# Two GNN layers in front of a slice attention: projections as three fp16 products, rows turned by DMA

## What was changed

The rows to be projected are split into a high and a low fp16 half (ScalarE writes the high ones, VectorE or GpSimd the low ones), and a DMA on SyncE's queue turns both halves from one SBUF buffer into another; TensorE's transposes and the copy out of PSUM behind them are gone. W_proj and W_r are scaled by 64 and split the same way on the chip, those of layer 2 by way of a scratch in DRAM. Each product by W_proj and W_r becomes three fp16 products, high by high, high by low and low by high; the scale is undone where PSUM is read. The product by W_l stays fp32. Within layer 1, the projection of a tile now lies at source 9 of the tile after, and the product by W_l at source 17. The y halves of the last five tiles are written straight into the table, once its last reader in layer 1 is done, instead of by the scratch (they are stored there too), and the last tile's projection stands behind the first 32 products of layer 2's sums.

```diff
-    TURN_AT, PROJECT_AT, WL_AT = 14, 18, 23
-    LAST_AT = [8, 12, 16, 21]
+    HALVES_AT, PROJECT_AT, WL_AT = 14, 9, 17
+    UNIT = 64.0
+    UNDO = 1 / UNIT, 1 / UNIT ** 2
+    TERMS = (0, 0), (0, 1), (1, 0)
+    LOWS_BY_POOL = [n for n in range(T) if n >= 11 and n not in (20, 21)]
...
+    w2_dram = nc.dram_tensor("w2_scratch", (2, P, 2, KC, C), F16, kind="Internal").ap()
...
-        wp = sb("wp", [P, KC, C])
-        wr = sb("wr", [P, KC, C])
+        wp = sb("wp", [P, 2, KC, C], F16)
+        wr = sb("wr", [P, 2, KC, C], F16)
...
-        hT = r.take([P, 2, KC, TN])
+        hT = r.take([P, 2, 2 * KC, P], F16)
+        halves = r.take([P, 2, 2 * C], F16)
         xpT = r.take([P, 2, KC, TN])
         xr_o = r.take([TN, 2, C])
-        y_half = r.take([TN, 2, 2 * C], F16)
+        y_half = xr_o[:, 1, :].bitcast(F16)
...
+        PIECES = (0, 8), (8, 16), (16, EARLIER)
...
+            def turn(k, n, par):
+                sp.wait_ge(lows_ready, T * k + n + 1)
+                if n >= 2:
+                    sp.wait_ge(xr_done[k], n - 1)
+                sp.dma_start_transpose(hT[:, par], halves[:, par]).then_inc(hT_in[par], 16)
...
+            def load_turn_store(i, par):
+                sp.wait_ge(xn_ready, i + 2)
+                load_x(i + 3, 1 - par)
+                turn(0, i + 1, 1 - par)
+                store_xr(i - 1, 1 - par)
+
+            for n in range(1, T - 3):
+                load_turn_store(n, n % 2)
...
-            load_layer(Wp2, Wr2, Wl2, bp2, bl2, w2_in)
-            with sp.Fori(1, CH) as ch:
+            sp.wait_ge(w2_stored, 16)
+            for m, w in enumerate((wp, wr)):
+                sp.dma_start(w[:, :, :, :], w2_dram[m]).then_inc(w2_in, 16)
+            load_weights(wl[:, :, :], Wl2, w2_in)
+            load_biases(bp2, bl2, w2_in)
+            def next_tiles(ch):
                 for j in range(CT):
+                    turn(1, CT * (ch - 1) + j, j % 2)
                     load_xr(0, CT * ch + j, j, False)
+
+            for ch in range(1, CH):
+                next_tiles(ch)
+            turn(1, EARLIER, 0)
             load_xr(0, LAST, 0, False)
+            turn(1, EARLIER + 1, 1)
...
+            for piece, (t0, t1) in enumerate(PIECES):
+                sp.wait_ge(y_half_stored[0], 16 * t1)
+                load_rows(y[0:TN, t0:t1, :], y_all[:, t0:t1, :], y_in2[piece])
+                for n in ((EARLIER + 2, EARLIER + 3), (LAST,), ())[piece]:
+                    turn(1, n, n % 2)
...
+            def row_lows(k, n, par, src):
+                pool.wait_ge(highs_ready, T * k + n + 1)
+                if k == 0:
+                    pool.wait_ge(lows_ready, n)
+                pool.tensor_tensor(halves[0:TN, par, C:2 * C], src, halves[0:TN, par, 0:C], ALU.subtract).then_inc(lows_ready, 1)
+
+            def front_lows(*tiles):
+                for n in tiles:
+                    if n in LOWS_BY_POOL:
+                        row_lows(0, n, n % 2, xn[:, n % 2, :])
...
+            def store_y(n):
                 pool.wait_ge(lo_ready[1], n + 1)
-                pool.dma_start(y2_t[bass.ds(n, 1)].rearrange("a p c -> p (a c)"),
-                               y_half[:, par, :] if half else y[0:TN, LAST, :]).then_inc(y_half_stored[par], 16)
+                late = isinstance(n, int) and n >= EARLIER
+                pool.dma_start(y2_t[bass.ds(n, 1)].rearrange("a p c -> p (a c)"), y[0:TN, n, :] if late else y_half
+                               ).then_inc(y_half_stored[late], 16)
+
+            def store_xr(n):
                 pool.wait_ge(xr_ready[1], n + 1)
-                pool.dma_start(xr2_dram[bass.ds(n, 1)].rearrange("a p c -> p (a c)"), xr_o[:, par, :]).then_inc(xr_stored[1][par], 16)
+                even = isinstance(n, int) and n >= EARLIER and n % 2 == 0
+                pool.dma_start(xr2_dram[bass.ds(n, 1)].rearrange("a p c -> p (a c)"), xr_o[:, int(even), :]
+                               ).then_inc(xr_stored[1][even], 16)
+
+            def next_tiles(ch):
+                for j in range(CT):
+                    if not isinstance(ch, int) or ch > 1 or j >= 2:
+                        store_y(CT * (ch - 1) + j - 2)
+                    row_lows(1, CT * (ch - 1) + j, j % 2, o_t[:, j, :])
+                    if not isinstance(ch, int) or ch > 1 or j >= 1:
+                        store_xr(CT * (ch - 1) + j - 1)
...
-            def turn(k, n, src):
-                pe.wait_ge((xn_ready, h_ready)[k], n + 1)
-                if not isinstance(n, int) or n >= 1:
-                    pe.wait_ge(hT_ready[k], n)
-                for kc in range(KC):
-                    last = pe.transpose(ps[:, 4, kc * TN:(kc + 1) * TN], src[:, kc * P:(kc + 1) * P], ident[0:TN, 0:TN])
-                last.then_inc(x_turned[k], 1)
-
-            def project(k, n, par):
-
-                pe.wait_ge(hT_ready[k], n + 1)
+            def project(k, n, par, half_n):
+
+                pe.wait_ge(hT_in[par], turns(k, half_n + 1, par))
                 if not isinstance(n, int) or n >= 1:
                     pe.wait_ge(xpT_ready[k], n)
                 for mc in range(KC):
-                    for kc in range(KC):
-                        last = pe.matmul(ps[:, 5, mc * TN:(mc + 1) * TN], wp[:, kc, mc * P:(mc + 1) * P], hT[:, par, kc, :],
-                                         start=(kc == 0), stop=(kc == 1))
+                    steps = [(a, b, kc) for kc in range(KC) for a, b in TERMS]
+                    for a, b, kc in steps:
+                        last = pe.matmul(ps[:, 5, mc * TN:(mc + 1) * TN], wp[:, b, kc, mc * P:(mc + 1) * P], hT[:, par, a * KC + kc, 0:TN],
+                                         start=(a, b, kc) == steps[0], stop=(a, b, kc) == steps[-1])
                 last.then_inc(xpT_done[k], 1)
                 if not isinstance(n, int) or n >= 1:
                     pe.wait_ge(xr_ready[k], n)
-                for kc in range(KC):
-                    last = pe.matmul(ps[0:TN, 7, 0:C], hT[:, par, kc, :], wr[:, kc, :], start=(kc == 0), stop=(kc == 1))
+                for a, b, kc in steps:
+                    last = pe.matmul(ps[0:TN, 7, 0:C], hT[:, par, a * KC + kc, 0:TN], wr[:, b, kc, :],
+                                     start=(a, b, kc) == steps[0], stop=(a, b, kc) == steps[-1])
                 last.then_inc(xr_done[k], 1)
...
-            def front(n, par):
-
-                if not isinstance(n, int) or n < T:
-                    turn(0, n, xn[:, par, :])
+            def front(n, par, half_n):
+
                 if not isinstance(n, int) or n >= 2:
                     times_wl(0, n - 2, par)
                 if not isinstance(n, int) or 1 <= n <= T:
-                    project(0, n - 1, 1 - par)
+                    project(0, n - 1, 1 - par, half_n)
...
+                    if piece == 2:
+                        pe.wait_ge(lo_ready[1], T)
+                        t1 = T
+                    for t in range(t0, t1):
+                        for j in range(CT):
+                            add_source(1, j, j, t)
+                    if piece == 0:
+                        last_tile()
+
+            def last_tile():
+                project(1, LAST, 0, LAST // 2)
+                times_wl(1, LAST, 0)
...
+                def next_steps(ch, j, t):
+                    n, half_n = CT * (ch - 1) + j - 1, CT // 2 * (ch - 1) + (j - 1) // 2
+                    if t == PROJECT_AT:
+                        project(1, n, (j - 1) % 2, half_n)
+                    if t == WL_AT:
+                        times_wl(1, n, (j - 1) % 2)
...
+                sum_tile(0, CH, 0, general, lambda t: next_steps(CH, 0, t))
+                project(1, EARLIER, 0, EARLIER // 2)
+                for n in range(EARLIER + 1, LAST):
+                    project(1, n, n % 2, n // 2)
+                    times_wl(1, n - 1, (n - 1) % 2)
+                times_wl(1, LAST - 1, (LAST - 1) % 2)
...
-            def turned_x(k, n, par):
-                act.wait_ge(x_turned[k], n + 1)
-                if not isinstance(n, int) or n >= 2:
-                    act.wait_ge(xr_done[k], n - 1)
-                act.activation(hT[:, par].rearrange("p k n -> p (k n)"), ps[:, 4, 0:KC * TN], ACT.Copy).then_inc(hT_ready[k], 1)
+            def rows_high(k, n, par, half_n, src):
+                act.wait_ge((xn_ready, h_ready)[k], n + 1)
+                if k or not isinstance(n, int) or n >= 2:
+                    act.wait_ge(hT_in[par], turns(k, half_n, par))
...
+                act.activation(halves[0:TN, par, 0:C], src, ACT.Copy).then_inc(highs_ready, 1)
...
+                    last = act.activation(xpT[:, par, mc, :], ps[:, 5, mc * TN:(mc + 1) * TN], ACT.Relu, bias=bias_p[:, mc:mc + 1],
+                                          scale=UNDO[k])
...
+            def weight_highs(first, to):
+                for m in range(2):
+                    act.activation(to[m], w_raw[:, first + m], ACT.Copy, scale=UNIT).then_inc(w_highs, 1)
...
+            def late_high(n):
```

(111 more changed lines are left out.)

317 lines of the change are left out of this document (165 added, 152 removed).

## What the kernel has to compute

```python
def _sage_conv(x, src, dst, W_proj, b_proj, W_l, b_l, W_r):
    n = x.shape[0]
    xp = jax.nn.relu(x @ W_proj + b_proj)
    msg_sum = jax.ops.segment_sum(xp[src], dst, num_segments=n)
    cnt = jax.ops.segment_sum(jnp.ones_like(dst, dtype=x.dtype), dst, num_segments=n)
    aggr = msg_sum / jnp.maximum(cnt, 1.0)[:, None]
    out = aggr @ W_l + b_l + x @ W_r
    norm = jnp.linalg.norm(out, axis=-1, keepdims=True)
    return out / jnp.maximum(norm, EPS)

h = jax.nn.relu(_sage_conv(_layernorm(x), src, dst, W_proj1, b_proj1, W_l1, b_l1, W_r1))
x = x + _sage_conv(h, src, dst, W_proj2, b_proj2, W_l2, b_l2, W_r2)
x = x + ffn(_layernorm(x), ...)      # slice attention, 8 heads, 64 slices
```

## Baseline

| | before |
|---|---|
| time, median of three | 632.22 us |
| the profiled execution, its time / its span | 633.19 us / 631.3 us |
| TensorE (PE) busy | 597.1 us, 95% of the span |
| VectorE (DVE) busy | 374.8 us, 59% |
| ScalarE (ACT) busy | 285.6 us, 45% |
| GpSimd (POOL) busy | 144.6 us, 23% |
| granted clock of TensorE, mean | 0.984 |
| busy share of the DMA engines, mean GB/s | 23.3% + 7.4% + 1.6%, 81 GB/s |

### Profiler output for the unedited kernel

The page is one execution under the profiler, slowest core; times in us unless marked ns, Lnnn a source line. Parts: engine busy times, 40 slices in busy tenths (PEclk is TensorE's granted clock), DMA queues, the critical chain, the costliest instruction groups (busy, mean ns, idle before and its releaser), DMA issues. The chain is left out here.

```text
span 631.3 us, 13284 instructions
## 1 busy us (share of the span) xinstructions
PE 597.1 (95%) x3806; PEld 444.9 (70%) x3806; DVE 374.8 (59%) x1038; ACT 285.6 (45%) x636; POOL 144.6 (23%) x202
## 2 busy tenths in 40 slices
PE   3988979899999999999999999999999999799898
PEld 2966868667777777777777766666666666577798
DVE  2848957777676676665742214323557889696432
ACT  2324646677676666666653201010135465663200
POOL 3184020000011010110111201101313466786000
PEclk9979998999999999999999999999999999799999
DMA  6333361300111111111111762123434345367165
GB/s 152 83 79 93 87 74 43 107 2 27 32 51 32 44 41 32 49 41 32 50 26 49 187 174 79 42 74 97 123 87 113 70 104 114 82 159 125 43 193 165
DMA packets 69767, 51.41 MB, mean 81 GB/s; under 512 B 35851, under 2 KB 66434, under 8 KB 69654
## 3 DMA queue, kind: packets, MB, share of 16 engines
q1 hardware_dynamic: 60699, 36.29, 23.3%
q0 software_dynamic: 5168, 11.31, 7.4%
q10 hardware_dynamic: 3850, 3.20, 1.6%
HBM read 27.63 MB, written 16.54 MB: 70 GB/s over the span
## 5 line engine op out<-in xcount | busy, mean ns | idle before, releaser
L950 PE MATMUL ps<-y,adj 125*125 125x512 f16 x1250 | 303.3, 379 | 1.7 <-ACT adj L1281 1.7
L950 PEld LDWEIGHTS ps<-y,adj 125*125 125x125 f16 (+1 forms) x1250 | 159.8, 136 | 75.5 <-ACT adj L1281 1.9
L1281 ACT ACTIVATE adj<-ps 128x500 f16<-128x500 f32 (+1 forms) x156 | 117.7, 758 | 58.4 <-PE ps L888 57.5
L1720 DVE SCALAR_TENSOR_TENSOR work<-ps,rcnt,work 125x256 f32<-125x256 f32 x100 | 48.2, 482 | 76.4 <-PE ps L950 42.8
L1551 DVE TENSOR_TENSOR work<-work,low_t 128x512 f16<-128x512 f16 x157 | 66.0, 421 | 23.9 <-PE ps L888 21.9
L888 PEld LDWEIGHTS ps<-work 128*128 128x128 f16 x628 | 49.4, 98 | 29.7 <-DVE work L1552 0.7
L741 POOL DMA_DIRECT2D y_scratch<-work x24 | 12.9, 537 | 247.9 <-DVE work L1519 247.9
L1552 DVE TENSOR_TENSOR work<-work,key_t 128x500 f16<-128x500 f16 x157 | 64.7, 412 | 0.0
L888 PE MATMUL ps<-work 128*128 128x125 f16 x628 | 62.3, 221 | 0.1
L1311 ACT ACTIVATE ps<-work 125x256 f32<-125x256 f32 x50 | 20.3, 405 | 92.4 <-DVE work L1720 92.4
L868 PE MATMUL ps<-wl,work 128*125 128x256 f32 x200 | 56.1, 405 | 5.4 <-DVE y L1519 4.9
(11 more groups left out here) (208 smaller groups left out, 686.0 us busy)
## 6 DMA issues: line engine op xcount, KB each, us to landing
work<-in_x SPq DMA_DIRECT2D x50, 112.0 KB
work<-xr_scratch SPq DMA_DIRECT2D x50, 112.0 KB
adj<-x_scratch SPq DMA_DIRECT2D x50, 112.0 KB
xr_scratch<-work POOLq DMA_DIRECT2D x25, 125.0 KB, 2.3
x_scratch<-work POOLq DMA_DIRECT2D x25, 125.0 KB, 2.2
y_scratch<-work POOLq DMA_DIRECT2D x24, 125.0 KB, 2.2
xr_scratch<-work SPq DMA_DIRECT2D x25, 112.0 KB
out<-adj ACTq DMA_DIRECT2D x25, 112.0 KB
```

The lines of the kernel that those rows point to most:

```text
L950: last = pe.matmul(ps[0:TN, j % AGG_BANKS[k], :], adj[0:TN, t, bass.ds(TN * n, TN)], y[0:TN, t, :], start=(t == 0), stop=(t == LAST))
L1281: act.activation(adj[:, :, bass.ds(g * SUB * D5, SUB * D5)].rearrange("p s (q d) -> p q s d", q=SUB), ps[:, BANK[q % GC], 0:SUB * KEYS].re ...
L1720: last = dve.scalar_tensor_tensor(out=o, in0=ps[0:TN, j % AGG_BANKS[k], half * C:(half + 1) * C], scalar=rcnt[0:TN, bass.ds(n, 1)], in1=o, ...
```

## A guess before measuring

The prediction took TensorE to bound the kernel where the change acts; 12 us in layer 1, 7 in its tail and 3 in the front stage sum to 22 us, so 610 us, with 8 in 10 between 600 and 623.

## Timing with the edit

New time over old: 1.0154, so slower.

The kernel after the change took 641.4 us (median of four runs, 641.12 to 646.25), against 632.2 us before (632.16 to 633.0): a ratio of 1.0154, with a 95% interval of 1.011 to 1.0199. It is slower by 9 us. The profiled execution took 646.25 us, with a span of 644.7 us and a mean granted clock of 0.974.

The account below looks back on a forecast made before the run.

Parts of the forecast that it names:

- 12 us from some twenty tiles in layer 1: Layer 1, tiles projected between the sums: TensorE saves 0.59 us per tile, all on the path, 12 us.
- 7 from its tail: Last five tiles of layer 1: about 3 us less work and about 4 us from earlier fetching and skipping DRAM.
- 3 in the front stage: Front stage: at most 15 us could go, but nearly full VectorE, split weights and edges leave 3 us.
- The part on TensorE's prices: Both projections per tile: 1.38 us in fp16 against 1.75 plus 0.22 for turning, saving 0.59 us per tile and layer.
- The 4 us of the forecast's 7: Layer 1's tail: table pieces fetched earlier and five tiles skipping the way through DRAM save about 4 us.
- the longer chain of each tile: Last five tiles of layer 1: high half, low half and DMA take some of the gain back, no separate size.
- The strongest way to slower: Front stage and tail: a DMA turning landing after some 6 us loses 25 to 30 us, about 645 us; slower: 5%.

## Looking back

### Why the prediction was wrong

The prediction was 610 us, 22 less than before: 12 us from some twenty tiles in layer 1, 7 from its tail, 3 in the front stage. The kernel took 641.4, 9 more. The part on TensorE's prices held. The step that failed and decides the outcome is the one on the front stage: TensorE as its bound and a gain of 3 us there, where the runs show a loss of 12 to 13. The 7 us of the tail failed too: the tail got 3 us longer. In a second profile of the kernel after, on another chip, the balance against before is: front stage 12.4 us longer, layer 1 5.5 shorter, layer 2 and the attention 3.2 longer, together the 10.1 us between the two spans (641.47 and 631.34).

**The price of the products was right.** It was put at 1.38 us per tile for the three-product form of both projections, against 1.75 us in fp32 and 0.22 for the turning. Start to start they took 1.31 us. TensorE's busy time fell from 597.1 to 576.3 us.

**The main cause is the front stage, which grew by 12 to 13 us.** Its end is the first of the neighbour sums: 115.4 us before, 128.2 after, 127.8 in the second profile. With the front stage of before put back under the layer 1 of after, and only the splitting of layer 2's weights left in it, the kernel took 1.0027 of the time of before (0.9995 to 1.0058), against 1.0127 to 1.0154 for the full change. The prediction read one window of 15 us (65 to 80 us), in which TensorE was busy for all 15 and VectorE for 13.87, took TensorE as the bound, and booked a gain of 3 us. It named VectorE's load in the same sentence and drew too little from it: it counted it as a brake on a gain of at most 15 us, and not as what would turn the gain into a loss. Over the whole stage (20 to 115 us) VectorE had been busy for 68.66 of 95 us, and for 76.53 of 107 (20 to 127 us) after. The share is lower than one may expect of a bound, because it takes turns with the others: normalise (VectorE), high half (ScalarE), low half (VectorE or GpSimd), turning (DMA), projections (TensorE), projected rows (ScalarE), product by W_l (TensorE), y halves (ScalarE, VectorE). Each engine takes its steps in a fixed order, so a step that comes late on one holds the next on all. The waits of TensorE for others in the stage rose from 11.1 to 35.0 us; the waits grew by 23.9 us and the stage by 12.4, so TensorE did save some 11.5 us of its own time here, and all of it turned into waiting.

Runs that changed one thing in the new front stage (the last two of them more), by the start of the neighbour sums:

| changed in the kernel after | sums begin, us | the time, ratio to before |
|---|---|---|
| nothing | 127.8 | 1.0127 |
| stores issued by ScalarE's queue, not SyncE's | 129.5 | 1.0161 |
| ScalarE: projected rows ahead of the next high half | 127.4 | 1.0128 |
| TensorE turns the halves, no DMA turning | 127.8 | 1.0275 |
| VectorE: one step of rows ahead of the edges | 126.4 | 1.0147 |
| VectorE: 13 low halves cut to two columns | 124.2 | 1.0114 |
| VectorE: rows and edges in the old order | 123.0 | 1.0091 |
| VectorE: both of the last two | 120.4 | 1.0101 |
| the front stage of before, with layer 2's weights split | 118.2 | 1.0027 |
| (the kernel before) | 115.4 | 1 |

Only what touches VectorE moved the end by more than half a microsecond to the better. Of the 12.4 us, the order of VectorE's steps and its thirteen low halves together account for 7.4. From there to the old front stage, with its fp32 products and its turning on TensorE, it is another 2.2 us that no run took apart. The last 2.8 us to the kernel before are put down to splitting layer 2's weights, which VectorE and ScalarE do in the same stage; the granted clock, 0.91 there and 0.93 before, may have part in them. The intervals of the times reach 0.3 to 0.6% to either side, so single rows of the last column aren't told apart; the order of the whole table rests on one profile each.

So VectorE's order and its added work are the largest part that was shown. A theory that TensorE's 16 us of saved work (25 tiles of 0.66) would come out once VectorE had its order and work back fell: that run should have begun its sums by 113 us and began them at 120.4. The wait that the trace names need not be the cause: putting ScalarE's projected rows ahead of its next high half took the wait for ScalarE from 10.5 to 0.2 us, that for VectorE went from 12.1 to 18.1, and the stage ended 0.4 us earlier.

When the delay arises is told by the start of the product by W_l for single tiles (us):

```
tile                           0     2     5    10    15    20    24
before                      16.2  23.5  43.7  62.9  78.4  99.9 112.3
after, second profile       20.4  31.7  49.7  69.3  87.8 112.4 124.8
both of VectorE's changes   16.7  24.3  44.2  64.3  82.7 105.7 117.3
the old front stage in it   16.3  23.8  45.8  65.1  80.8 102.8 115.2
```

The first tiles are 4 to 8 us late, the distance is 6 us at tiles 5 and 10, and it doubles between tiles 10 and 20, at a pace of 4.3 us per tile against 3.7. VectorE's two changes take away the lateness of the first ten tiles (1.4 us at tile 10) but hardly that pace: from tile 10 to 20 they still lose 4.4 us of the 6.1. What paces these tiles isn't shown. GpSimd makes the low halves of tiles 11 to 19, at 0.80 us in place of VectorE's 0.39, and VectorE itself waits for the loads of x, 18.1 us over the stage (15 to 121 us) with both changes in and 7.1 before (15 to 116):

```profile
DVE work L1503 <- DMA work<-in_x: 7.1, 4, 3.6
```

```profile
DVE work L1608 <- DMA work<-in_x: 18.1, 11, 4.5
```

Each of these loads now shares SyncE's queue with a turning and a store. Neither GpSimd's low halves nor the place of the loads was changed in a run.

The Trainium skill, "Perfetto Trace Analysis", section "Identifying the Most-Contended Engine", says that the busy share of matrix products is not a good measure of how close the Tensor engine is to its limit, and names the share of the weight loads as one of two measures to use instead. In the window that was read, the products stood at 15.00 of 15 us and the weight loads at 13.49, so both called TensorE nearly full, and yet less work on it didn't shorten the stage.

**The gain in layer 1 was smaller, and the tail lost.** Here the prediction had 19 us. From one output tile to the next, over seventeen of them, the second profile takes 9.31 us (169.84 to 328.11) where before took 9.79 (151.84 to 318.20): 0.48 us per tile instead of the 0.59 that were forecast, 8.1 us over the seventeen instead of 12 over some twenty. From the first product of layer 1 to the first of layer 2 it is 236.4 us against 244.4; but the last tile's projection, 2.5 us, has moved behind that point, so the layer is 5.5 us shorter and not 8. So the rest of the layer, its first tiles and the tail from which the prediction expected 7 us, comes out 2.6 us longer (8.1 less 5.5). The tail alone shows it more plainly: from the first product of the last output tile to the first of layer 2, with the projections of five tiles in each, it is 22.2 us before (337.54 to 359.72) and 25.3 in the second profile (338.80 to 364.14). The 4 us of the forecast's 7 that were to come from the pieces of the table being fetched earlier rested on no row. The windows of the tail, with the columns us, PE, PEld, DVE, ACT and POOL busy, clock, DMA share and GB/s, in the kernel before and then in the second profile of after:

```profile
318.00:360.00 42.00, 40.22 (x241) 30.75 (x240) 15.11 (x42) 17.16 (x48) 7.53 (x14) 1.00 0.32 76
```

```profile
328.00:364.00 36.00, 29.50 (x207) 21.84 (x206) 10.72 (x29) 12.15 (x37) 11.60 (x20) 0.95 0.64 132
```

TensorE goes from 1.8 idle us in 42 to 6.5 in 36, and the DMA share doubles. The waits of VectorE in layer 1 of the second profile (168 to 365 us) show a new one at the top, and the timeline shows one of them in the tail, with SyncE's queue (SPq) ahead of it:

```profile
DVE work L1853 <- DMA work<-xr_scratch: 41.1, 19, 6.7
DVE work L1681 <- PE ps L971: 9.9, 15, 1.3
```

```profile
336.83 1.19 SPq L466 DMA_TRANSPOSE work<-work  x1
...
338.06 1.08 SPq L453 DMA_DIRECT2D work<-xr_scratch  x2
...
342.06 1.00 DVE L1853 SCALAR_TENSOR_TENSOR work<-ps,rcnt,work 125x256 f32<-125x256 f32 x2 [6.67 <-DMA work<-xr_scratch]
```

The load of a tile's x @ W_r rows stands behind the turning of another tile in SyncE's queue, and the turning waits for that tile's low half. The place in the queue is only a small part of it, though: the program lets the load itself wait for the same low half, since it overwrites the buffer of the rows that are halved, and the turning is issued 0.03 us behind the end of that low half in 23 of the 25 tiles. So moving the load ahead of the turning would save the 1.19 us of the turning's issue, and little more. Before, the load waited for TensorE's turning of those rows; now a high half (ScalarE), a low half (GpSimd) and that issue lie ahead of it. VectorE waits for the load, 41.1 us in 19 waits, where the kernel before has no wait of VectorE for a DMA among its longest (150 to 360 us). In the middle of the layer VectorE seems to have room for this, since the pace per tile got better; in the tail TensorE stands idle as well. This reading comes from the trace and the program alone, and no run tested it. It was foreseen only in half a sentence, that the longer chain of each tile takes some of the gain back.

**The strongest way to slower was the wrong one.** It said that a turning by DMA has no row and might take 6 us to land, for a time of about 645 us. The list of DMA issues in the trace of before had one, for the turnings of the attention, and that of after has the new ones (operation, count, median us to landing). Before, then after:

```profile
adj<-adj SPq DMA_TRANSPOSE x25, 3.1
```

```profile
work<-work SPq DMA_TRANSPOSE x50, 3.0
```

A turning lands 3.0 us after its issue, most stores of 125 KB in the same trace after 2.2 to 2.6. The Trainium skill, "Advanced Engine Details and Errata", section "X-Bar Transpose (TRN2)", says that transpose DMAs are as fast as regular ones; by these medians a turning takes 0.4 to 0.8 us longer. The kernel with the turning on TensorE was slower still, 1.0275, with the same end of the front stage. So the time came out near the 645 us named for that case, but for another reason: that is chance, and no merit of the forecast.

**What stays open.** Layer 2's sums and the attention, which the change doesn't touch, take about 3 us more in the second profile (from the first product of layer 2 to the end, 277.3 us less the 2.5 of the moved projection, against 271.6). Of these, 1.3 us lie in the sums of layer 2 (150.9 us less 2.5, against 147.1) and 1.9 behind them. The granted clock explains little of it: it is 0.99 over this stretch in both, with some 8 us at the 1.2 GHz level against 6.8, by an estimate half of the difference, 0.6 us. The cause stays open. The first profile of after, and that of the kernel with both of VectorE's changes, also have about 3.3 us more than the second profile of after at the start of layer 1's projections. There TensorE waits for the turned halves for 2.33 and 2.35 us, where the second profile has 0.50, and behind that wait the clock is granted at half for 3.4 us (0.50, the 1.2 GHz level, from 169.4 and from 161.0 us), in which one product takes 634 ns where the greatest is otherwise 422 to 427. This is why the latter kernel's time need not be lower than 638 although its front stage is shorter; why the halves land late in some executions stays open.

### What to carry to other kernels

In a stage where several engines pass each tile along in a fixed order, price the change on every engine and find the one whose added steps or changed order fall into the chain; less work on TensorE can be worth nothing there, as here, even when its busy row is full in a window, and an engine at 13.87 of 15 beside it is a warning. Measure such a stage by the time at which its last product can start, and change one supplier at a time: a wait that vanishes on one engine may come back whole on another. When a chain of steps in front of a buffer's last reader gets longer, look at the load that waits to refill that buffer, and when a DMA is added to a queue, at what stands behind it there.

### What the runs showed of the hardware

A turning of two fp16 halves (a tile of 128 rows by 512 columns) from one SBUF buffer to another occupies the issuing queue for 1.2 us and lands 3.0 us after (median of 50); a store and a load of a tile's rows beside it, each issued as two DMAs, occupy it for 1.03 and 0.78 us. An fp16 product of 125 columns costs about 0.054 us from start to start (0.65 us for twelve, 263.81 to 264.46), one of 256 columns 0.11 (0.66 us for six, 264.46 to 265.12), so that three fp16 products instead of one in fp32 take 0.75 of the time (1.31 against 1.75 us). The low half of a tile takes 0.39 us on VectorE and 0.80 on GpSimd (mean of 37).
